# Who issues the four small weight transfers of a tile: SyncE or ScalarE

## The edit

The four transfers move from SyncE's order into ScalarE's, right behind the exponential that makes the weights, with the same two waits (for the exponential itself, and for GpSimd's spread of the tile before). All calls of `place_weights` leave SyncE's order. In the written-out part, the load of `xt` also waits for the last dot product of the tile two earlier.

```diff
             def load_token_rows(tile):
                 t, p, n = tile
                 done(sp, "maxed8", tile, 2)
+                if isinstance(t, int):
+                    done(sp, "dot3", tile, 2)
                 sp.dma_start(xt[p][:], ...)
...
-            def place_weights(tile):
-                t, p, n = tile
-                done(sp, "exped", tile)
-                done(sp, "spreaded", tile, 1)
-                for s in range(ST):
-                    sp.dma_start(weight[:, s * JR:(s + 1) * JR], expo[p][s * BL:(s + 1) * BL, :].rearrange("b (q j) -> b q j", q=Q)
-                                 ).then_inc(placed[p], 16)
...
                     store(at(6))
                     load_token_rows(at(0))
                     load_pos(at(1))
-                    place_weights(at(1))
                     load_block_rows(at(0))
...
             def exp_logits(tile):
                 done(act, "lmaxed", tile)
                 act.activation(expo[tile[1]][:], logit[:], ACT.Exp, bias=neg_lmax[:, 0:1], accum_out=expo_sum[:, 0:1]).then_inc(S["exped"], 1)
+                t, p, n = tile
+                done(act, "exped", tile)
+                done(act, "spreaded", tile, 1)
+                for s in range(ST):
+                    act.dma_start(weight[:, s * JR:(s + 1) * JR], expo[p][s * BL:(s + 1) * BL, :].rearrange("b (q j) -> b q j", q=Q)
+                                  ).then_inc(placed[p], 16)
```

More of the change, by code:

```diff
@@ L419, in _ @@
             load_mats()
-            place_weights(at_tile(0))
             load_wide()
@@ L426, in _ @@
             load_sproj()
-            place_weights(at_tile(1))
             load_pos(at_tile(0))
@@ L431, in _ @@
             load_pos(at_tile(1))
-            place_weights(at_tile(2))
             load_token_rows(at_tile(4))
             load_block_rows(at_tile(3))
-            place_weights(at_tile(3))
             load_pos(at_tile(2))
@@ L441, in _ @@
             load_pos(at_tile(4))
-            place_weights(at_tile(4))
             with sp.Fori(LAGS // 2, TILES // 2 - 1) as h:
@@ L456, in _ @@
                 load_pos(at(1))
-                place_weights(at(1))
                 load_last_block_rows(at(0)) if k == TILES - 1 else load_block_rows(at(0))
-            place_weights(at_tile(23))
             load_pos(at_tile(23))
```

## What the kernel has to compute

```python
w = einsum('bnkd,do->bnko', blocks, w_proj_w)[..., 0] + w_proj_b[0]
w = softmax(w, axis=-1)                       # 16 weights per block
wmean = einsum('bnk,bnkd->bnd', w, blocks)
wvar = einsum('bnk,bnkd->bnd', w, (blocks - wmean[:, :, None, :])**2)
bmax = blocks.max(axis=2)
out = concatenate([wmean, sqrt(wvar + 1e-8), bmax]) @ s_proj_w + s_proj_b
...                                           # layer norm, attention, routed FFN
```

## Where the time went without the edit

| | before |
|---|---|
| time, median of 3 runs | 602.8 us (602.44 to 603.43) |
| the profiled execution | 602.21 us, span 600.2 us |
| busy: PE / VectorE / ScalarE / GpSimd | 517.7 / 525.6 / 352.3 / 274.8 us |
| mean DMA rate over the span | 193 GB/s |
| shares of the chain that ended last | VectorE 43%, issue 14%, PE 12%, DMA 10%, GpSimd 10%, ScalarE 7%, SyncE's queue 3% |
| transfers `weight<-expo` | 96, 2 KB each, median 6.4 us from issue to landing |
| ScalarE idle ahead of the squares, for `xx` | 31.2 us in 20 waits |
| the one transfer that ScalarE issues (`wproj_row`) | 0.39 us on ScalarE's queue, at the start |

### Its profile

How to read it: one execution, slowest core, us unless ns; L and a number is a source line. 1 busy time by engine, 2 the same in 40 slices (tenths; PEclk the granted TensorE clock), 3 DMA queues, 4 the chain that set the end, 5 groups by cost and what they waited for, 6 DMA issues and landing times.

```text
span 600.2 us, 10025 instructions
## 1 busy us (share of the span) xinstructions
PE 517.7 (86%) x2542; PEld 293.4 (49%) x2542; DVE 525.6 (88%) x1611; ACT 352.3 (59%) x710; POOL 274.8 (46%) x470
## 2 busy tenths in 40 slices
PE   0396977998899899989988998999899899987797
PEld 0133444556545654655565456546554645552453
DVE  5869997999999999999999999999999999975552
ACT  0226769667766676666676666766676574532131
POOL 0303245555545544654555555545544665541131
PEclk9999899999999999999999999999999999999599
DMA  8998998477766966796578668766966704000200
GB/s 328 319 323 282 301 264 242 170 183 246 240 210 167 276 219 192 185 287 202 181 222 260 200 160 272 235 194 175 286 215 181 202 2 167 10 9 15 79 0 1
DMA packets 39780, 115.57 MB, mean 193 GB/s; under 512 B 16833, under 2 KB 23313, under 8 KB 36369
## 3 DMA queue, kind: packets, MB, share of 16 engines
q1 hardware_dynamic: 39618, 115.23, 63.6%
q10 hardware_dynamic: 144, 0.13, 0.2%
HBM read 111.93 MB, written 3.09 MB: 192 GB/s over the span
## 4 chain that ended last, share of the span: by engine, by line
DVE 43%; issue 14%; PE 12%; DMA 10%; POOL 10%; ACT 7%; SPq 3%; DVEq 1%; ACTq 0%; POOLq 0%
DVE product L1293 16%; DMA xt<-in_x 5%; DVE bn L1331 5%; POOL offset L491 5%; DMA xx<-in_x 5%; POOL rstd L487 3%; DVE late L1395 2%; ACT L739 2%; DVE kb L1359 2%; PE psum L1082 2%; DVE mv L1336 2%; DVE max L1304 2%; PE psum L1091 1%; PE psum L1114 1%; DVE h L1352 1%
## 5 line engine op out<-in xcount | busy, mean ns | idle before, releaser
L1293 DVE CUSTOM_DVE_ANT_0 product<-xt,psum,wproj_row 128x256 f32<-128x256 f32 x384 | 161.4, 476 | 3.2 <-DMA xt<-in_x 1.4
L975 PE MATMUL psum<-mats,aT 128*128 128x512 f32 x288 | 141.2, 613 | 8.3 <-ACT aT L722 5.6
L664 ACT ACTIVATE xx<-xx 128x4096 f32<-128x4096 f32 x24 | 86.8, 3618 | 31.2 <-DMA xx<-in_x 31.2
L933 PE MATMUL psum<-xx,spread 128*32 128x512 f32 x768 | 87.4, 595 | 0.4 <-issue 0.4
L975 PEld LDWEIGHTS psum<-mats,aT 128*128 128x128 f32 x288 | 51.3, 191 | 70.1 <-issue 58.5
L958 PE MATMUL psum<-mats,stats 128*128 128x256 f32 x288 | 66.3, 380 | 0.8 <-DMA mats<-in_mats 0.6
L958 PEld LDWEIGHTS psum<-mats,stats 128*128 128x128 f32 x288 | 54.5, 190 | 10.0 <-ACT stats L691 1.1
L487 POOL TENSOR_TENSOR rstd<-ve,const 128x1 f32<-128x1 f32 x96 | 53.0, 552 | 7.5
L1304 DVE TENSOR_TENSOR max<-xt 128x2048 f32<-128x2048 f32 x24 | 55.7, 2319 | 0.0
L484 POOL TENSOR_TENSOR neg_mean<-mv,const 128x1 f32<-128x1 f32 x48 | 11.4, 238 | 89.9 <-DVE mv L1336 89.9
L933 PEld LDWEIGHTS psum<-xx,spread 128*32 128x32 f32 x768 | 22.7, 109 | 60.5 <-issue 60.5
(11 more groups left out here) (163 smaller groups left out, 1038.7 us busy)
## 6 DMA issues: line engine op xcount, KB each, us to landing
xx<-in_x SPq DMA_DIRECT2D x92, 512.0 KB, 9.6
xt<-in_x SPq DMA_DIRECT2D x22, 2048.0 KB, 7.9
pos<-in_L_tok_pos_emb SPq DMA_DIRECT2D x24, 128.0 KB, 8.2
tower_out<-h SPq DMA_DIRECT2D x23, 128.0 KB, 2.2
mats<-in_mats SPq DMA_DIRECT2D x1, 2828.0 KB, 17.5
xt<-in_x SPq DMA_DIRECT2D x4, 512.0 KB, 7.1
xt<-in_experts SPq DMA_DIRECT2D x1, 2048.0 KB, 9.6
weight<-expo SPq DMA_DIRECT2D x96, 2.0 KB, 6.4
```

The source lines that it names most:

```text
L664: act.activation(xx[p][:, 1, :], xx[p][:, 0, :], ACT.Square).then_inc(S["squared"], 1)
L933: last = pe.matmul(bank[0][s * BL:(s + 1) * BL, :], spread[:, s, j, :], xx[p][:, :, col:col + D], start=(j == 0), stop=(j == JR - 1), tile ...
L975: last = pe.matmul(to, aT[:, c, :], w[:, c, :], start=(c == 0), stop=(c == 1))
L1293: last = dve.tensor_tensor_reduce(out=product[:, j, :], in0=xt[p][:, c * D:(c + 1) * D], in1=wproj_p[:, 0:D], scale=1.0, scalar=wproj_b, o ...
```

## Measured

Change in run time: +4.2%.

The changed kernel takes 628.33 us (median of 4 runs, 627.68 to 629.0) and the kernel before 602.89 us on the same chip: a ratio of 1.0422, with a 95% interval of 1.0404 to 1.044. The forecast was 607.5 us, 612 at most. The direction was right; the loss, 25.4 us, was more than five times the 4.6 us that were forecast.

The account below looks back on a forecast made before the run. VectorE was taken as nearly always busy, with ScalarE's stretch from exponential to mean on the path; 602.8 + 4.5 (loop) + 0.5 (start and tail) = 607.8 us; predicted 607.5 us, range 601 to 612 us.

Parts of the forecast that it names:

- the stretch of ScalarE from the exponential to the mean is on the path: Loop: VectorE waits 0.26 us a period for ScalarE's mean and square; slack ahead of z is one to three microseconds.
- Four issues take 2.59 us on ScalarE as they do on SyncE: Behind the logits' exponential: the four issues were assumed to take ScalarE the 2.59 us measured on SyncE.
- The way to a faster kernel: Issues on ScalarE far shorter than on SyncE (0.39 us hint), only earlier xx loads count: about 600 us; chance of faster 0.21.
- 0.25 us left in each period, 4.5 us for the loop: Loop: what is left of z's lateness after the gain from earlier xx, 0.25 us in 18 periods, 4.5 us.
- a lateness of 0.6 us: Loop: z starts late behind the issues, about 0.1 us in one period and 1.0 in another; 0.6 us taken over the periods.
- subtracted 0.35 us: Loop: SyncE may issue xx about 2 us earlier, so xx, squares and exponential come perhaps 0.35 us earlier.
- That the weights land sooner gains nothing: Earlier landing of the weights was held to bring no gain, as GpSimd hardly waits for them.
- Start and tail cost 0.5 us in sum: Start: about 1 us gained by constants and later xx loads; start and tail: issues delay ScalarE about 1.5 us; 0.5 us added.

## Looking back

### Why the prediction had the sign right and the size wrong

The main cause of the measured outcome is that issuing a transfer takes ScalarE about 0.6 to 0.8 us, in its own order, and ScalarE's order was on the path. With every needed transfer left on SyncE and four idle issues (copies that nothing reads) added to ScalarE, the kernel lost 16 us when they stood in the loop (617.28 against 601.18 us) and 5 us when they stood behind the exponentials of tiles 1 to 4 (607.32 against 602.27 us). With the loop's issues put back on SyncE (and the loads held for tile 1's weights), the period was 20.54 us again, as before, instead of 21.16. Of the changed kernel's 26.3 us up to the mean of the last tile, 10.5 us are lost in the loop and about 5 us in the prologue in this way, and probably the tail's 3.2 us too. The second cause, about 6 to 7 us, is that bulk loads got ahead of the weights at the start.

- **That the stretch of ScalarE from the exponential to the mean is on the path, and the kernel gets slower: right.** VectorE's wait for the mean and square in the loop went from 4.4 us in 17 waits to 13.3 us in 17.
- **Four issues take 2.59 us on ScalarE as they do on SyncE: right in kind, too low.** They took 2.5 to 3.2 us in the loop, 2.85 in the mean. The way to a faster kernel, that an issue takes far less on ScalarE (0.39 us at the start of the kernel hinted at it), did not come about.
- **0.25 us left in each period, 4.5 us for the loop: mis-sized.** The loop lost 0.62 us in each of 17 periods, 10.5 us. The forecast took a lateness of 0.6 us and subtracted 0.35 us because `xx` can be issued earlier. The part taken off came about: ScalarE's wait for `xx` fell from 31.2 to 19.2 us in total, and over 17 periods the exponential started 0.29 us in the mean behind the start of VectorE's maximum of the logits, instead of 0.69. (With the idle issues in the loop, where SyncE issues `xx` no earlier, it was 0.36, so the earlier `xx` need not be what brought it.) The term that was too small is the issues, 2.85 us in the mean instead of 2.59. From the start of that maximum to the start of `z` it was 3.95 us in the mean, against 3.40 before, so `z` was 0.55 us late; with issues of 2.59 us it would have been 0.29 us, near the forecast. VectorE's longer wait for the mean and square is 8.9 of the 10.5 us; the rest is not assigned. In some periods nothing could be gained, as an exponential can start no earlier than the end of that maximum: in the period whose exponential is at 314.08 us it started 0.03 us behind it (0.04 before), and from the start of the maximum to `z` it was 3.96 us against 3.41 (316.09 to 319.50).
- **That the weights land sooner gains nothing: the premise was wrong.** They landed later, 9.3 us in the median instead of 6.4. On a queue of their own they still landed among the loads that were already issued. That GpSimd hardly waits for them holds in the loop; at tile 1 it had waited 21.70 us for them before, and 30.74 us after.
- **Start and tail cost 0.5 us in sum: the largest miss.** They cost 12.5 and 3.2 us. The forecast counted 1.5 us of delay for ScalarE, and took off 1 us because constants and later loads are no longer held behind the exponentials. But loads (2 MB of `xt` and 2 MB of `xx`) got ahead of tile 1's weights, which then took 11.0 us to land instead of 3.1 at the first of the four, and GpSimd's spread came at 63.51 us instead of 50.30. ScalarE now had the wait for that spread in its own order and stood for 6 us. With the loop's weights back on SyncE and the order of the loads restored, the kernel took 610.26 us, and tile 4's mean came 7 us earlier than in the changed kernel (tile 3's 6.2 us), still 5.7 us later than before; the idle issues behind the exponentials of tiles 1 to 4 alone made it 4.7 us late. The constants landed no earlier: PE's first work moved from 24.2 to 24.6 us, as the 2.8 MB of matrices were issued ahead of them either way. The tail's 3.2 us are not isolated by a run; four issues of 3.34 us stand there ahead of ScalarE's copies of the statistics, and in the run with the loop's weights on SyncE and the tail's on ScalarE the last two tiles lost 3.4 us.

The Trainium skill, page "DMA: Bandwidth & Descriptors", section "Issuing engines are not separate DMA queues", says that transfers run on the same 16 engines and interleave whichever engine started them, and that issuing from several engines saves sequencer time only. The trace agrees: with the 16 engines' mean share at 0.98 to 1.13 in every stretch of 2 us between 44 and 64 us, the four transfers of 2 KB on ScalarE's queue took 11.0 to 15.7 us to land.

How the loss of the prologue divides is settled to a few us only. Two kernels that do the same up to tile 3's mean reached it 3.5 us apart. And holding the loads for tile 1's weights alone brought its mean from 69.85 to 60.38 us but gave back only 1.5 us at tile 4 and left the time at 625.3 us: tile 2's weights were late instead, with its spread at 72.47 us after a wait of 12.62 us. In the kernel before, with one 2 MB load moved ahead of tile 1's weights and ScalarE free, the spread was 5.8 us late and the time 603.78 us, no measurable loss. So one tile 5.8 us late is not enough by itself; how much of the 6 to 7 us comes from the loads and how much from ScalarE standing for the spread was not told apart.

### What to carry to other kernels

An issue is an instruction of the engine that gives it: count its time (here 0.6 to 0.8 us) in that engine's order, and put it on an engine whose wait at that place is longer than the issues. SyncE's waits ahead of an urgent small transfer also hold back the bulk loads behind it; take the small transfer out of that order, and the loads run ahead of it. On either queue it then landed late: the first of tile 1's four took 11.0 us on ScalarE's queue, and 13.1 us on SyncE's with one 2 MB load moved ahead of it. Read the prologue as closely as the loop: there two loads ahead of the weights moved a tile's spread by 13 us.

### What the runs showed of the hardware

The longest issues came where many transfers were outstanding. In the changed kernel's prologue single issues on SyncE took 3.97, 1.77 and 3.53 us, with 16, 14 and 11 transfers not yet landed, where most take about 0.6; one with 15 outstanding took 0.61 us, so their number alone does not decide it. The first two:

```profile
21.02 3.97 SPq L356 DMA_DIRECT2D mats<-in_mats  x1
25.03 1.77 SPq L398 DMA_DIRECT2D pos<-in_L_tok_pos_emb  x1
```

TensorE's granted clock fell while it waited for the late spread. The timeline and three windows after (in each, the third number from the end is the granted clock):

```profile
64.61 5.17 PE L925 MATMUL psum<-xx,spread 128*32 128x512 f32 x32 [7.70 <-POOL spread L494]
```

```profile
58.00:60.00 2.00, 0.00 (x0) 0.00 (x0) 0.37 (x1) 0.40 (x2) 0.00 (x0) 1.00 1.08 267
60.00:62.00 2.00, 0.00 (x0) 0.00 (x0) 0.00 (x0) 0.00 (x0) 0.00 (x0) 0.73 1.07 271
62.00:64.00 2.00, 0.00 (x0) 0.00 (x0) 0.00 (x0) 0.00 (x0) 0.49 (x1) 0.50 1.13 297
```

PE had been idle since 57 us; the clock was granted at 1.00 from 58 to 60 us and at 0.50 (the lower of its two levels, 1.2 GHz) from 62 to 64 us, and the weighted sums of tile 1 took 5.17 us instead of the 3.64 us that they took before, at most 1.5 us of the prologue's loss. The clock had also been at 0.50 from 52 to 54 us, with PE busy throughout.
